# A linear-attention and mixture-of-experts block: setup products with 128 moving columns, and another order of the setup

### Which function is being tuned?

```python
mod = (_silu(c) @ wmod).reshape(B, 6, 1, -1)
sa, ca, ga, sb, cb, gb = (mod[:, i] for i in range(6))
ga = (2 * (ga >= 0) - 1) * jnp.maximum(jnp.abs(ga), 0.25)
gb = (2 * (gb >= 0) - 1) * jnp.maximum(jnp.abs(gb), 0.25)
h = _layernorm(x) * (1 + ca) + sa
# attention: q = relu(h Wq' + bq), k = relu(h Wk' + bk), v = h Wv' + bv
#   s = gamma * s + k v',  z = gamma * z + k,  y = (q s) / (q z + EPS)
x = x + ga * attention(h)
h = _layernorm(x) * (1 + cb) + sb
# experts: e = argmax(h Wr' + br), y = relu(h W1[e]' + b1[e]) W2[e]' + b2[e]
x = x + gb * experts(h)
```

### Which lines change?

The small products write 128 columns, by giving their moving operand again and again (`again`), into a `wide` output whose further columns nobody reads. Late setup goes to its own bank (`o1`), with semaphores of its own, so that the value bias is read first, and the rows of the second layer come behind the first score. The expert matrices are prepared in the order W2, W1 (before: W1, W2), so that the floor is first needed by matrix 1, and its chain stands in slots (1, 0) and (1, 1). Two more filler counts change, and the last addition of the last tile is done by VectorE. Left out of the diff: names of semaphores, the swapped indices of W1 and W2, and the call of `b1_bound`, which goes to slot (-1, 0).

```diff
--- before.py
+++ after.py
@@ -60,7 +60,7 @@
 EXP_ONE = 1 << 23
 HID_SCALE = 2.0 ** -23
 W_AT = DV + P
-GB_AT = DV + B * NE
+GB_AT = B * NE + 2 * NE
 B1_AT = GB_AT + DK * B
 
 
@@ -577,6 +579,11 @@
                         need(act, s_kv, n - 1)
                         act.activation(kg[:, r, :], bank["k"][:, 0:D], ACT.Copy,
                                        scale=decay[:, P - 1:P]).then_inc(s_kg, 1)
+                    if n == 0:
+                        act.wait_ge(s_rows, 1)
+                        for b, rows_b in enumerate((shift_b, scale_b)):
+                            act.activation(rows_b, bank[f"o{b}"].rearrange("p (b d) -> p b d", b=B),
+                                           ACT.Copy).then_inc(s_rows_sb, 1)
                 if it := att_item(k, u, NORM2):
                     n, g, r = it
                     act.wait_ge(s_rs2, n // B + 1)
@@ -622,11 +629,6 @@
                         last = act.activation(wqk_b[:, u, :, h, :], wqkv_sb[:, 0:2, h, :], ACT.Copy,
                                               scale=scale_at[:, h, u:u + 1])
                     last.then_inc(s_wqk, 1)
-                if (k, u) == (0, 1):
-                    act.wait_ge(s_rows, 1)
-                    for b, rows_b in enumerate((shift_b, scale_b)):
-                        act.activation(rows_b, bank[f"o{b}"].rearrange("p (b d) -> p b d", b=B),
-                                       ACT.Copy).then_inc(s_rows_sb, 1)
                 hi_piece(k, u, 1)
 
             slots(act, *ATT, slot)
@@ -807,12 +810,17 @@
                 dve.wait_ge(s_misc, 32)
                 dve.tensor_reduce(b1_max, b1_sb[:], AX_X, ALU.max, apply_absolute_value=True).then_inc(s_bound, 1)
 
-            def setup_rows():
+            def value_bias():
                 dve.wait_ge(s_vbias, 1)
-                dve.tensor_copy(bias_v[:], bank_kv[:, :, 0:DX])
-                dve.tensor_copy(tiny_raw.rearrange("p k b -> p (k b)"), bank_kv[:, 0, GB_AT:GB_AT + DK * B])
-                dve.tensor_copy(b1_all, bank_kv[:, 0, B1_AT:B1_AT + NE])
-                dve.tensor_tensor(logit_c[:], bank_kv[:, 0, DV:DV + B * NE].rearrange("p (b e) -> p b e", b=B),
+                dve.tensor_copy(bias_v[:], bank_kv[:, :, 0:DX]).then_inc(s_bias_v, 1)
+                dve.wait_ge(s_bias_v, 1)
+
+            def setup_read():
+                dve.wait_ge(s_late, 1)
+                of_late = bank["o1"]
+                dve.tensor_copy(tiny_raw.rearrange("p k b -> p (k b)"), of_late[:, GB_AT:GB_AT + DK * B])
+                dve.tensor_copy(b1_all, of_late[:, B1_AT:B1_AT + NE])
+                dve.tensor_tensor(logit_c[:], of_late[:, 0:B * NE].rearrange("p (b e) -> p b e", b=B),
                                   br_sb[:].unsqueeze(1).to_broadcast([P, B, NE]), ALU.add).then_inc(s_setup_read, 1)
                 dve.wait_ge(s_setup_read, 1)
 
@@ -841,8 +849,7 @@
                 dve.wait_ge(s_xscale, 1)
                 step(dve.tensor_scalar(hid_unit, x_scale, HID_SCALE, None, ALU.mult))
                 dve.tensor_scalar(y_unit, x_unscale, 1.0 / HID_SCALE, None, ALU.mult)
-                step(dve.memset(w_piece[:, :, PIECES:PIECES + 1], 2.0 ** -60))
-                floors = w_piece[:, 0:NM:2, PIECES]
+                floors = w_piece[:, 1:NM:2, PIECES]
                 step(dve.tensor_scalar(floors, b1_all, hid_unit, 2.0 / P, ALU.mult, ALU.mult))
                 dve.tensor_scalar(floors, floors, 2.0 ** -60, None, ALU.max).then_inc(s_floor, 1)
 
@@ -931,8 +939,6 @@
                     return
                 if (k, u) == (0, 0):
                     router_columns()
-                    b1_bound()
-                    setup_rows()
                 attend, score = att_item(k, u, ATTEND), att_item(k, u, SCORE)
                 if attend:
                     n, g, r = attend
@@ -989,8 +995,11 @@
                                       ALU.mult).then_inc(s_xe, 1)
                     if n == 0:
                         dve.wait_ge(s_init, INIT)
+                        value_bias()
                     need(dve, s_kv, n - 1)
                     dve.tensor_tensor(v_ext[:, r, 0:DX], bank["va"][:, 0:DX], bias_v[:, r, :], ALU.add).then_inc(s_v, 1)
+                    if n == 0:
+                        setup_read()
                 if k < FULL or u == 0:
                     lo_piece(k, u, 1 if k < FULL else 0)
                 if (k, u) == (FULL, 1):
@@ -1001,9 +1010,10 @@
                     consts16()
                 if u == 0 and k < FULL and (m := matrix_at(k, HI)) is not None:
                     scale_matrix(m)
-                if (k, u) == (0, 1):
+                if (k, u) == (1, 0):
                     gate(gate_bt, tiny_raw).then_inc(s_gbt, 1)
                     token_bound()
+                if (k, u) == (1, 1):
                     token_scale()
                 max_piece(k, u, 1)
 
@@ -1108,7 +1118,7 @@
 
                 if i == 1:
                     need(dve, s_hp, 2 * n)
-                of = w[:, bass.ds(m, 1)].rearrange("p a i (h f) -> p (a i h) f", h=DK)
+                of = w[:, bass.ds(m + 1, 1)].rearrange("p a i (h f) -> p (a i h) f", h=DK)
                 now = w1_now.rearrange("p i (h f) -> p (i h) f", h=DK)
                 dve.tensor_copy(now[:, :, i * F // 2:(i + 1) * F // 2],
                                 of[:, :, i * F // 2:(i + 1) * F // 2]).then_inc(s_w1, 1)
@@ -1162,6 +1172,11 @@
                     dve.wait_ge(s_ys, 2 * n + 1)
                     dve.tensor_tensor(done_rows[:, r % 4, :], done_rows[:, r % 4, :], gate_now[:, r % 4, :],
                                       ALU.mult).then_inc(s_ys, 1)
+                    if n == NT - 1:
+                        dve.wait_ge(s_ys, 2 * n + 2)
+                        dve.wait_ge(s_done, n)
+                        dve.tensor_tensor(done_rows[:, r % 4, :], done_rows[:, r % 4, :], tok[:, r, 0:D],
+                                          ALU.add).then_inc(s_done, 1)
 
             slots(dve, *FFN, slot)
 
@@ -1178,12 +1193,20 @@
             pe.wait_ge(s_csilu, 1)
             pe.wait_ge(s_cmod[0], 16)
 
+            def wide(out, a, n):
+
+                return out[:, a:a + P].rearrange("p (r n) -> p r n", n=n)
+
+            def again(columns, n):
+
+                return columns.unsqueeze(1).to_broadcast([P, P // n, n])
+
             def mod_widths(name, i, j, at_m=0):
 
                 for m in range(i * DK, j * DK):
                     for k in range(DK):
-                        last = pe.matmul(bank[name][:, at_m + m * B:at_m + (m + 1) * B], wmod_sb[:, k, m * P:(m + 1) * P],
-                                         c_silu[:, k, :], start=(k == 0), stop=(k == DK - 1))
+                        last = pe.matmul(wide(bank[name], at_m + m * B, B), wmod_sb[:, k, m * P:(m + 1) * P],
+                                         again(c_silu[:, k, :], B), start=(k == 0), stop=(k == DK - 1))
                 last.then_inc(s_modt, 1)
 
             def each_lane(column):
@@ -1209,17 +1232,19 @@
                 last.then_inc(s_xt, 1)
 
             mod_widths("k", 0, 2)
-            keep_busy("o1", 4)
+            keep_busy("o1", 5)
             pe.wait_ge(s_cmod[1], 16)
             mod_widths("va", 2, 5)
             pe.wait_ge(s_const, 16)
             transpose_x(0, 0)
+            keep_busy("o1", 4)
             pe.wait_ge(s_gat, 1)
             rows_of_width(both("o0"), gate_at).then_inc(s_garow, 1)
             pe.wait_ge(s_u, 1)
             for h in range(DK):
-                last = pe.matmul(bank["va"][:, 32:32 + B * NE], con("ones"),
-                                 u_t[:, h].rearrange("p b e -> p (b e)"), start=(h == 0), stop=(h == DK - 1))
+                last = pe.matmul(wide(bank["va"], 32, B * NE), con("ones"),
+                                 again(u_t[:, h].rearrange("p b e -> p (b e)"), B * NE), start=(h == 0),
+                                 stop=(h == DK - 1))
             last.then_inc(s_usum, 1)
             pe.wait_ge(s_wqkv, 32)
             pe.wait_ge(s_modt_ready, 1)
@@ -1237,8 +1262,8 @@
                 pe.wait_ge(s_wvr, 16)
                 for c in range(DK):
                     for h in range(DK):
-                        last = pe.matmul(bank["o1"][:, c * B * NE:(c + 1) * B * NE],
-                                         wv_rows_sb[:, h, c * P:(c + 1) * P], gu_t[:, h].rearrange("p b e -> p (b e)"),
+                        last = pe.matmul(wide(bank["o1"], c * B * NE, B * NE), wv_rows_sb[:, h, c * P:(c + 1) * P],
+                                         again(gu_t[:, h].rearrange("p b e -> p (b e)"), B * NE),
                                          start=(h == 0), stop=(h == DK - 1))
                 last.then_inc(s_wvx, 1)
 
@@ -1248,16 +1273,23 @@
                 rows_of_width(bank_kv[:, :, 0:D], vb_t)
                 for b in range(B):
                     for c in range(DK):
-                        pe.matmul(bank_kv[:, b, D:DX], each_lane(vb_t[:, c, b:b + 1]), u_t[:, c, b, :],
```

(46 more changed lines are left out.)

### What did one profiled run look like?

The page is one execution under the profiler, slowest core; times in us unless marked ns, Lnnn a source line. Parts: engine busy times, 40 slices in busy tenths (PEclk is TensorE's granted clock), DMA queues, the critical chain, the costliest instruction groups (busy, mean ns, idle before and its releaser), DMA issues.

```text
span 479.3 us, 13645 instructions
## 1 busy us (share of the span) xinstructions
PE 449.8 (94%) x4291; PEld 402.7 (84%) x4291; DVE 387.1 (81%) x1011; ACT 305.0 (64%) x804; POOL 262.4 (55%) x430
## 2 busy tenths in 40 slices
PE   8998999999999999999468999999999999999992
PEld 5997888898988898887334899999999999999991
DVE  2217899999999999999896887888788877888861
ACT  1213476666666666656532978787888788778870
POOL 2011267777767777775627455666656666664332
PEclk8568999999999999999798999999999999999997
DMA  8710624444544544431103344333433344522110
GB/s 283 242 75 1 203 85 155 155 155 155 155 155 155 155 155 153 133 134 44 46 23 107 86 97 104 82 97 85 104 85 100 78 112 85 93 59 54 44 28 0
DMA packets 43571, 51.69 MB, mean 108 GB/s; under 512 B 24811, under 2 KB 37356, under 8 KB 41328
## 3 DMA queue, kind: packets, MB, share of 16 engines
q1 hardware_dynamic: 37552, 36.67, 26.7%
q0 software_dynamic: 4992, 12.60, 9.8%
q10 hardware_dynamic: 960, 1.57, 1.0%
HBM read 35.22 MB, written 13.50 MB: 102 GB/s over the span
## 4 chain that ended last, share of the span: by engine, by line
PE 44%; issue 20%; POOL 19%; DVE 10%; DMA 2%; POOLq 2%; ACT 1%; ACTq 0%; DVEq 0%
PE ps_qk L1317 11%; POOL arena L526 7%; PE ps_va L1327 6%; POOL arena L538 5%; POOL out_rows L542 5%; PE ps_o L1278 5%; PE ps_kv L1285 5%; PE ps_va L1306 3%; PE ps_o L1274 2%; PE ps_o L1400 2%; DMA w<-in_wmod 2%; POOL arena L533 1%; PE ps_x L1208 1%; PE ps_k L1296 1%; POOLq L531 1%
## 5 line engine op out<-in xcount | busy, mean ns | idle before, releaser
L1400 PE MATMUL ps_o<-w,arena 128*128 x936 | 108.7, 273 | 0.6 <-DVE arena L1099 0.5
L1400 PEld LDWEIGHTS ps_o<-w,arena 128*128 128x128 f16 x936 | 89.8, 98 | 10.8 <-issue 1.1
L1113 DVE COPY w<-w 128x2048 f16 x78 | 60.0, 771 | 33.3 <-issue 22.0
L658 ACT ACTIVATE arena<-ps_qk,arena 128x128 f32<-128x128 f32 x156 | 44.6, 369 | 40.1 <-PE ps_qk L1386 40.1
L1317 PE MATMUL ps_qk<-arena,wqk_b 128*128 128x128 f32 x512 | 64.2, 280 | 0.0
L542 POOL DMA_INDIRECT out_rows<-arena,slot_token x39 | 43.7, 1120 | 33.4 <-POOL arena L538 31.5
L1317 PEld LDWEIGHTS ps_qk<-arena,wqk_b 128*128 128x128 f32 x512 | 61.4, 196 | 0.0
L1386 PE MATMUL ps_qk<-arena,w 128*128 128x128 f16 x936 | 58.7, 219 | 1.6 <-DMA arena<-arena 0.5
L1386 PE MATMUL ps_va<-arena,w 128*128 128x128 f16 x936 | 58.6, 219 | 0.2 <-DVE w L1113 0.2
L1386 PEld LDWEIGHTS ps_qk<-arena,w 128*128 128x128 f16 x936 | 55.1, 98 | 3.6 <-DMA arena<-arena 1.5
L1099 DVE TENSOR_TENSOR arena<-arena 128x512 f16<-128x512 f32 x78 | 53.5, 685 | 5.1 <-ACT arena L666 3.6
(11 more groups left out here) (191 smaller groups left out, 852.2 us busy)
## 6 DMA issues: line engine op xcount, KB each, us to landing
w<-in_w_raw SPq DMA_DIRECT2D x16, 1024.0 KB, 5.3
token_rows<-arena SPq DMA_DIRECT2D x64, 128.0 KB, 1.9
arena<-in_x SPq DMA_DIRECT2D x32, 128.0 KB, 2.1
b_sb<-in_b2b SPq DMA_DIRECT2D x1, 1024.0 KB, 5.7
w<-in_wmod ACTq DMA_DIRECT2D x1, 768.0 KB, 7.3
w<-in_wqkv SPq DMA_DIRECT2D x1, 768.0 KB, 8.3
arena<-token_rows,slot_token POOLq DMA_INDIRECT x39, 3.8
out_rows<-arena,slot_token POOLq DMA_INDIRECT x39, 2.5
```

The source lines that it names most:

```text
L658: last = act.activation(hid[:, f, :], bank[("qk", "va")[h]][:, (f % 4) * P:(f % 4 + 1) * P], ACT.Relu, bias=consts_now[:, r, f:f + 1], sca ...
L1113: dve.tensor_copy(now[:, :, i * F // 2:(i + 1) * F // 2], of[:, :, i * F // 2:(i + 1) * F // 2]).then_inc(s_w1, 1)
L1400: last = pe.matmul(bank[f"o{n % 2}"][:, 0:D], hid_parts[:, r % 2, b, f, :], w[:, bass.ds(m + 1, 1), a, f * D:(f + 1) * D].rearrange("p a d ...
```

### How fast was the old version?

| stretch, us | PE busy | DVE busy | granted clock |
|---|---|---|---|
| 5 to 10 | 4.52 | 2.44 | 0.90 |
| 10 to 30 | 19.03 | 4.92 | 0.50 |
| 30 to 35 | 5.00 | 0.00 | 0.71 |
| 35 to 40 | 5.00 | 3.69 | 0.66 |
| 40 to 50 | 7.10 | 6.76 | 1.00 |
| 50 to 60 | 10.00 | 7.66 | 1.00 |
| 70 to 90 | 20.00 | 19.93 | 1.00 |

### Faster or slower?

New time over old: 0.9693, so faster.

The changed kernel took 469.56 us, median of 4 runs (467.88 to 471.92); the kernel before took 484.23 us, median of 4 (481.7 to 488.28). The ratio is 0.9693, with a 95% interval of 0.9601 to 0.9785: 14.7 us less by the medians. The profiled execution took 469.77 us, its span is 467.5 us (before 479.3 us). The bias products (L1230 before, L1255 after) are widened too; their lines are not in the diff shown.

A forecast was written before the change was run, and what follows sets the result against it. TensorE at half clock was taken to bound the head of the attention stage. A 15.5 us gain, less 1 to 1.5 us given back, plus a few tenths from the last addition, made 14.5 us: 472 us, range 466 to 479.

The forecast's parts named there:

- The main cause, the clock: Head of the attention stage: TensorE at 0.50 from 9 to 33 us; 128-column products were expected to hold the clock at full.
- 128 columns cost nothing: Small setup products at half clock: 2 columns took 219 ns each, 128 columns 235 ns, so narrowness gains nothing.
- The start: Setup from 9.16 us: first attend near 31 us instead of 45.02, first scale product 33 instead of 48.6, gain 15.5 us.
- The work between: Setup products from the second modulation part's landing at 9.16 us to the first attend, which was put near 31 us.
- What the moved VectorE chains give back: Chains of about 2 and 1.6 us move into steps with some 1.5 us free each: 1 to 1.5 us lost.
- the rest only shifts: Attention stage behind the start: a steady pipeline of VectorE and TensorE that only shifts; the last addition gives a few tenths.
- The way to the other side: Clock drops anyway while VectorE makes the gate; order pays some 3 us, chains on full VectorE make 488 us; no separate chance.

### Why was the prediction right?

The forecast was 472 us, 14.5 us less than a kernel before taken at 486.6 us; measured were 469.56 us against 484.23 us, 14.7 us less. The mechanism was right, and two terms of the sum were off in opposite directions. That 14.5 and 14.7 lie so close is partly luck: against 13 more runs of the kernel before (median 483.17 us) the gain is 13.6 us, and the two profiled executions differ by 11.6 us (481.34 and 469.77).

**The main cause, the clock, was right.** The small fp32 products of the setup wrote 2 to 16 columns, and TensorE, busy for 19.03 of the 20 us from 10 to 30 us, was granted 0.50, 1.2 GHz. With 128 columns it was granted 1.00, 2.4 GHz, throughout, and the durations agree: the 24 records of the bias products took 2.84 us in place of 5.26. Shown by itself: the kernel before with nothing but the wider products took 472.9 us in place of 483.17 us, and its first attend started at 35.35 us in place of 45.02; the changed kernel with narrow products put back took 477.03 us in place of 469.56. The slow stretch of the kernel before was not made of narrow products alone. About 12 of its 19 busy us were theirs, but the first projection (16 records with 128 columns) ran at 0.50 between them too: 3.76 us, where the changed kernel took 1.95 us for the same records. So the clock of a product does not go by its own width alone; the products around it matter. The Trainium skill's page "TensorE: Matmul & The Clock Gate" (What's actually happening) says that the gate goes by how busy the engine has been recently, and knows the same two levels. The levels agree with this trace; busy time as the profile counts it does not explain it, since the busy share was near 1 in the narrow stretch at half clock, and an idle window (9 to 10 us of the changed kernel) stood in a stretch at full clock.

**That 128 columns cost nothing was right.** 24 records with 2 columns at full clock took 2.82 us (in the changed kernel with narrow products), with 128 columns 2.84 us. So up to 128 the columns do not set the pace of such fp32 products. The weight loads were busy all of that time, which fits that they set it, but no run takes the two apart.

**The start was sized wrong.** The prediction added up the setup, counting from the second part of the modulation weights landing at 9.16 us. In the traces of the four kernels with wide products the products on that part started at 9.98 to 10.62 us, after waits of 1.35 to 1.75 us on the transfer. So the first attend came at 32.40 us and not at 31, the first scale product at 34.85 us and not at 33, and that gain was 13.8 us and not 15.5. The work between was sized well: from the start of these products to the first attend it took 21.8 us, forecast and measured. The wide products are not what held the landing back: this transfer of 768 KB took 7.3 us from issue to landing in the trace of the kernel before, 8.1 to 8.7 us with wide products, and 8.1 us in the changed kernel with narrow ones. That is one trace of each kernel; why the one was quicker stays open.

**What the moved VectorE chains give back was sized too high.** Said were 1 to 1.5 us; the step between the first two scale products was 12.55 us with the chains in it and 11.95 us with the chains put back ahead of it: 0.6 us. With this, the lead in the attention stage was 13.3 us, where the sum had 14 to 14.5.

**That the rest only shifts was right for the attention stage.** The lead was 13.3 us at the third and at the eleventh matrix and 13.1 us at the routing. The last addition on VectorE gave 0.3 us. The spans of the profiled executions differ by only 11.8 us, since the expert products ran over 204.2 us in place of 202.4 (first to last start of the first layer's). Half of that is not the doing of the new order: the kernel before with wide products alone, whose expert stage is untouched, took 203.3 us for it, and had the same wait of 1.9 us at the second tile, which the trace of the kernel before has at 0.5 us. The four kernels with the new order took 203.9 to 204.4 us; whether the order costs the remaining 0.6 to 1.1 us is not shown.

**The way to the other side was sized wrong.** The prediction's strongest other outcome had the clock fall all the same and only the order pay, some 3 us, with a slower kernel in the end. The clock did not fall. With narrow products put back into the changed kernel, so that it did, the kernel took 477.03 us, still 6.1 us less than the kernel before; these 6.1 us are of the order, the added fillers and the last addition together. On top of wide products, with the old fillers, the order and the last addition give 3.4 us (472.9 - 469.53). Of these the later floor is 1.4 us and the last addition 0.3; the remaining 1.7 us is about what is left of three waits that only the kernel with the old order has (0.71, 1.98 and 0.92 us, 3.6 in all, in its trace), and was not taken apart further. The two parts, 10.3 and 6.1 us each by itself, do not add up to 14.7 or 13.6: by the traces the slow stretches of the clock fall elsewhere in the changed kernel with narrow products. Whether its order or its added fillers moved them was not tested.

### What carries over to other kernels?

Where TensorE is busy and still shows a granted clock of 0.50, look at how many columns its products move: if the same count of records takes the same time with 128 columns, widening them costs nothing in the engine, and here it brought 24 records from 5.26 to 2.84 us. The further columns of the output need room that nobody else is using at that time. Widen first and measure that alone; here it made 10.3 of 13.6 us by itself, and 7.5 us on top of the rest, while the fillers added for the same end made none once the products were wide. A chain that one engine waits for at the start of a pipeline may be moved behind that start by changing which item is handled first.

### What was not expected of the hardware?

The clock's record can be missing: in the trace of the changed kernel with narrow products the clock column said 1.00 from 5 to 24 us, while 24 equal records took 5.12 us early in that stretch and 2.82 us late in it. The Trainium skill's page "TensorE: Matmul & The Clock Gate" (Seeing it yourself) warns that such events in a trace have been observed to be unreliable, and this trace agrees. A duration of a known shape (24 narrow fp32 records: 2.8 us or 5.1 to 5.3 us) is the better clock.

The narrow kernels may also scatter more. The two with narrow products ranged over 478.79 to 484.48 us (12 runs, with a thirteenth at 487.13) and 474.22 to 480.81 us (10 runs), the four with wide ones over 0.6 to 4.0 us each, but with only 4 runs each, and fewer runs show a smaller range. In the trace of the kernel before the first 16 narrow records took 1.92 us, in that of the changed kernel with narrow products 3.44 us, behind the same eleven fillers: when the clock falls under narrow products differs from trace to trace.
